# First tokens loaded alone, later loads held back, bias centring on ScalarE, tables later on GpSimd, and engine orders changed

**Trace summary.** One profiled execution on the slowest core, in us unless ns is written; L12 is line 12 of the kernel. 1 busy time (PEld: TensorE's weight loads), 2 busy tenths in 40 slices (PEclk: granted clock), 3 DMA queues, 4 the chain that ended last, 5 costly groups with the idle time before them and its releaser, 6 DMA issues.

```text
span 105.8 us, 1976 instructions; the slowest of 8 cores (104.6 to 105.8 us)
## 1 busy us (share of the span) xinstructions
PE 84.5 (80%) x651; PEld 62.1 (59%) x651; DVE 60.7 (57%) x213; ACT 61.3 (58%) x217; POOL 33.4 (32%) x89
## 2 busy tenths in 40 slices
PE   5986988988889888896797976887795789798820
PEld 3765875667757666574276534635544569497710
DVE  1065666676666765765196358538728905527672
ACT  3215557676576654753079549939949983454510
POOL 7773343420235324642500002301300501642510
PEclk9999999999999999999999999999999999999997
DMA  1988898000000000000000000000000000000001
GB/s 17 252 246 289 282 258 280 28 3 3 0 0 0 0 0 0 0 6 0 0 0 0 6 0 0 3 0 3 6 0 0 0 0 6 0 0 0 0 0 50
DMA packets 1606, 4.60 MB, mean 43 GB/s; under 512 B 182, under 2 KB 700, under 8 KB 1468
## 3 DMA queue, kind: packets, MB, share of 16 engines
q1 hardware_dynamic: 1440, 4.21, 13.7%
q10 hardware_dynamic: 156, 0.27, 1.1%
HBM read 4.34 MB, written 0.13 MB: 42 GB/s over the span
## 4 chain that ended last, share of the span: by engine, by line
PE 48%; DVE 23%; ACT 14%; issue 5%; DMA 4%; POOL 4%; DVEq 0%; POOLq 0%
PE psum L798 16%; PE psum L795 7%; ACT prob L719 6%; ACT ek L628 5%; PE psum L842 5%; DVE hT L416 4%; PE psum L948 4%; PE psum L967 4%; DMA own<-in_own 4%; DVE nkmax L421 3%; POOL rstd L337 3%; DVE negmax L507 3%; PE psum L1011 3%; DVE stats L492 2%; PE psum L954 2%
## 5 line engine op out<-in xcount | busy, mean ns | idle before, releaser
L719 ACT ACTIVATE prob<-psum,negmax 128x128 f32<-128x128 f32 x64 | 17.4, 423 | 9.0 <-DVE negmax L507 9.0
L507 DVE TENSOR_REDUCE negmax<-psum 128x4 f32<-128x512 f32 x16 | 10.3, 676 | 10.4 <-PE psum L948 10.4
L337 POOL TENSOR_TENSOR rstd<-mv,minus_half 128x1 f32<-128x1 f32 x9 | 5.0, 552 | 34.1 <-DVE mv L494 34.1
L267 POOL TENSOR_TENSOR rstd<-var,minus_half 128x1 f32<-128x1 f32 x12 | 6.6, 550 | 23.0 <-DVE var L392 23.0
L803 PE MATMUL psum<-fill 128*128 128x256 bf16 x77 | 11.9, 310 | 1.2 <-DVE fill L374 1.2
L628 ACT ACTIVATE ek<-psum,nkmax 128x128 f32<-128x128 f32 x12 | 4.4, 368 | 12.7 <-DVE nkmax L421 12.7
L954 PE MATMUL psum<-ident,prob 128*128 128x128 f32 x64 | 9.9, 278 | 1.1 <-ACT prob L719 0.7
L803 PEld LDWEIGHTS psum<-fill 128*128 128x128 bf16 x77 | 8.5, 112 | 3.7 <-DVE fill L374 1.2
L954 PEld LDWEIGHTS psum<-ident,prob 128*128 128x128 f32 x64 | 7.2, 141 | 2.5 <-ACT prob L719 2.5
L416 DVE TENSOR_SCALAR hT<-psum,own 128x128 f32<-128x128 f32 x12 | 4.9, 409 | 5.6 <-PE psum L795 5.6
L798 PE MATMUL psum<-w_layer,hT 128*128 128x128 f32 x24 | 5.9, 326 | 2.7 <-DVE hT L416 2.7
(11 more groups left out here) (130 smaller groups left out, 196.7 us busy)
## 6 DMA issues: line engine op xcount, KB each, us to landing
w_layer<-in_w_layer SPq DMA_DIRECT2D x1, 1024.0 KB, 8.9
w<-in_w SPq DMA_DIRECT2D x2, 512.0 KB, 15.1
row<-in_rows SPq DMA_DIRECT2D x1, 896.0 KB, 13.6
w_att<-in_w_att SPq DMA_DIRECT2D x1, 512.0 KB, 11.1
w_layer<-in_w_layer ACTq DMA_DIRECT2D x1, 256.0 KB, 4.6
w_layer<-in_w_layer SPq DMA_DIRECT2D x1, 256.0 KB, 6.0
own<-in_own SPq DMA_DIRECT2D x1, 144.0 KB, 4.3
context<-in_context SPq DMA_DIRECT2D x1, 128.0 KB, 9.6
```

The source lines that it names most:

```text
L267: pool.tensor_tensor(m.rstd[b][:, :], m.var[b][:, 1:2], m.minus_half[:, :], ALU.pow).then_inc(s.rstd_done[b], 1)
L337: pool.tensor_tensor(m.rstd2[b][:, :], m.mv[b][:, 1:2], m.minus_half[:, :], ALU.pow).then_inc(s.rstd2_done[b], 1)
L507: dve.tensor_reduce(m.negmax[b][:, HS * r:HS * r + HS], m.banks[b][:, r, :].rearrange("p (j n) -> p j n", j=HS), AX.X, ALU.max, negate=Tru ...
L719: last = act.activation(m.prob[b][:, h, :], m.banks[b][:, r, P * j:P * j + P], ACT.Exp, bias=m.negmax[b][:, h:h + 1])
```

**Old kernel.**

| what | before |
| --- | --- |
| time, median of 3 (lowest to highest) | 107.88 us (107.26 to 108.54) |
| the profiled execution's own time | 107.62 us |
| its span on the slowest core (all cores) | 105.8 us (104.6 to 105.8) |
| granted TensorE clock, all cores | 0.992 to 0.998 |
| TensorE matmul busy | 84.5 us (80%) |
| VectorE busy | 60.7 us (57%) |
| ScalarE busy | 61.3 us (58%) |
| GpSimd busy | 33.4 us (32%) |
| landing of `own` (144 KB) after its issue | 4.3 us |
| landing of the first layer's weights (256 KB) | 4.6 us |

**Task.**

```python
for l in range(6):
    h = layernorm(x, gamma[l], beta[l])
    q, k, v = split(h @ w_qkv[l], 3)
    q = softmax(q, axis=1)            # over tokens
    k = softmax(k, axis=2)            # over features
    context = einsum('bic,bjc->bij', k, v)
    x = einsum('bic,bij->bjc', q, context) @ w_out[l] + b_out[l] + x
x = layernorm(x_in + x)
y = layernorm(mha(x, x, causal) + x); y = layernorm(mha(y, ctx) + y)   # 16 heads of 8
y = layernorm(relu(y @ f_w1 + f_b1) @ f_w2 + f_b2 + y)
x = layernorm(x + y)
x = layernorm(x + relu(x @ w1[0] + b1[0]) @ w2[0] + b2[0])
```

**Modification.** The load of `own` is split: the first sequence's tokens go alone with a semaphore of their own, the second's tokens and the columns follow, and SyncE waits for those to land before it issues the remaining loads, in a new order with the third layer's weights by themselves. VectorE takes the first sequence's statistics on the first tokens alone. The centring of the output biases moves from VectorE (three instructions) to ScalarE (two). GpSimd makes the bf16 identity and the causal mask in half-steps 4 and 5, and makes the value columns after the power and the context heads of a half-step. ScalarE centres the later layers' weights in every second half-step and after the context. TensorE runs 20 instead of 24 matmuls on zeros ahead of its first wait, and issues the other sequence's scores ahead of the last weighted sum. The remaining moved lines are of `keep_warm` calls with a count of 0, or leave the order on the engine as it was.

```diff
...
 
 
 def sync_program(sp, m, s, a):
-    sp.dma_start(m.own[:, :], a.own).then_inc(s.own_in, 16)
+    sp.dma_start(m.own[:, 0:P], a.own[:, 0:P]).then_inc(s.tokens_in, 16)
+    sp.dma_start(m.own[:, P:], a.own[:, P:]).then_inc(s.own_in, 16)
+    sp.wait_ge(s.own_in, 16)
     sp.dma_start(m.w_layer[:, 1, :], a.w_layer[:, 1, :]).then_inc(s.w_second_in, 16)
-    sp.dma_start(m.w_layer[:, 2:, :], a.w_layer[:, 2:, :]).then_inc(s.w_layers_in, 16)
+    sp.dma_start(m.w_layer[:, 2, :], a.w_layer[:, 2, :]).then_inc(s.w_third_in, 16)
     sp.dma_start(m.context[:, :, :], a.context).then_inc(s.context_in, 16)
+    sp.dma_start(m.w_layer[:, 3:, :], a.w_layer[:, 3:, :]).then_inc(s.w_layers_in, 16)
     sp.dma_start(m.w_att[:, :, :], a.w_att).then_inc(s.w_att_in, 16)
     sp.dma_start(m.row[:, :, :], a.rows.to_broadcast([P, NROWS, P])).then_inc(s.rows_in, 16)
     sp.dma_start(m.w1[:, :, :], a.w1).then_inc(s.w1_in, 16)
...
         pool.memset(m.x_stats[b][:, 8:9], EPS_MOMENT).then_inc(s.eps_set, 1)
         pool.memset(m.stats[b][:, 6:8], 0.0).then_inc(s.eps_set, 1)
         pool.memset(m.stats[b][:, 8:9], EPS_MOMENT).then_inc(s.eps_set, 1)
-    pool.memset(m.ident_bf[:, :], 0.0).then_inc(s.ident_bf_set, 1)
-    pool.memset(m.mask[:, :, :], 0.0).then_inc(s.mask_set, 1)
-    pool.wait_ge(s.ident_bf_set, 1)
-    pool.affine_select(out=m.ident_bf[:, :], in_=m.ident_bf[:, :], compare_op=ALU.not_equal, fill=1.0, base=0,
-                       pattern=[[-1, P]], channel_multiplier=1).then_inc(s.ident_bf_set, 1)
-    pool.wait_ge(s.mask_set, 1)
-    pool.affine_select(out=m.mask[:, :, :], in_=m.mask[:, :, :], compare_op=ALU.is_ge, fill=MASKED, base=0,
-                       pattern=[[0, HS], [-1, P]], channel_multiplier=1).then_inc(s.mask_set, 1)
     pool.memset(m.pick[:, :, :], 0.0).then_inc(s.pick_set, 1)
     pool.wait_ge(s.pick_set, 1)
     pool.affine_select(out=m.pick[:, :, :], in_=m.pick[:, :, :], compare_op=ALU.not_equal, fill=1.0, base=0,
                        pattern=[[-1, DEPTH], [0, P]], channel_multiplier=1).then_inc(s.pick_set, 1)
     pool.wait_ge(s.half_set, 1)
+
+    def identity_half():
+
+        pool.memset(m.ident_bf[:, :], 0.0).then_inc(s.ident_bf_set, 1)
+        pool.wait_ge(s.ident_bf_set, 1)
+        pool.affine_select(out=m.ident_bf[:, :], in_=m.ident_bf[:, :], compare_op=ALU.not_equal, fill=1.0, base=0,
+                           pattern=[[-1, P]], channel_multiplier=1).then_inc(s.ident_bf_set, 1)
+
+    def causal_mask():
+
+        pool.memset(m.mask[:, :, :], 0.0).then_inc(s.mask_set, 1)
+        pool.wait_ge(s.mask_set, 1)
+        pool.affine_select(out=m.mask[:, :, :], in_=m.mask[:, :, :], compare_op=ALU.is_ge, fill=MASKED, base=0,
+                           pattern=[[0, HS], [-1, P]], channel_multiplier=1).then_inc(s.mask_set, 1)
 
     def power(b, l):
 
...
             centred_weights(k // 2 + 1)
         if first[1]:
             power(*first)
-        if k < 4:
-            value_columns(k // 2, k % 2)
         for b in range(B):
             j = k - (2 * CONTEXT_K + 1 + b)
             if 0 <= j < HS:
                 context_heads(b, j)
             if j == HS:
                 context_values(b)
+        if k < 4:
+            value_columns(k // 2, k % 2)
+        if k == 4:
+            identity_half()
+        if k == 5:
+            causal_mask()
         if k == 4:
             pool.wait_ge(s.own_in, 16)
             pool.tensor_scalar(m.bq_scaled[:, :], m.col[:, C_BQ:C_BQ + 2], SCALE, None, ALU.mult).then_inc(s.bq_scaled_set, 1)
...
 
     dve.memset(m.fill[:, :], 0.0).then_inc(s.fill_set, 1)
 
+    dve.wait_ge(s.tokens_in, 16)
+    dve.bn_stats(m.x_stats[0][:, 0:6], m.xin[:, 0, :]).then_inc(s.x_stats_done[0], 1)
+    dve.wait_ge(s.eps_set, 4 * B)
+    dve.wait_ge(s.x_stats_done[0], 1)
+    dve.bn_aggr(m.mv[0][:, :], m.x_stats[0][:, :]).then_inc(s.x_aggr_done, 1)
     dve.wait_ge(s.own_in, 16)
-    for b in range(B):
-        dve.bn_stats(m.x_stats[b][:, 0:6], m.xin[:, b, :]).then_inc(s.x_stats_done[b], 1)
-    dve.wait_ge(s.eps_set, 4 * B)
-    for b in range(B):
-        dve.wait_ge(s.x_stats_done[b], 1)
-        dve.bn_aggr(m.mv[b][:, :], m.x_stats[b][:, :]).then_inc(s.x_aggr_done, 1)
+    dve.bn_stats(m.x_stats[1][:, 0:6], m.xin[:, 1, :]).then_inc(s.x_stats_done[1], 1)
+    dve.wait_ge(s.x_stats_done[1], 1)
+    dve.bn_aggr(m.mv[1][:, :], m.x_stats[1][:, :]).then_inc(s.x_aggr_done, 1)
+
     def moments(b, l):
 
 
...
     def variance(b, l):
         dve.wait_ge(s.x_stats_done[b], l + 1)
         dve.bn_aggr(m.var[b][:, :], m.x_stats[b][:, :]).then_inc(s.var_done[b], 1)
-
-    def centred_bias():
-
-        dve.wait_ge(s.b_out_in, 16)
-        dve.bn_stats(m.b_stats[:, :], m.b_out[:, :]).then_inc(s.b_moments, 1)
-        dve.wait_ge(s.b_moments, 1)
-        dve.bn_aggr(m.b_mean[:, :], m.b_stats[:, :]).then_inc(s.b_moments, 1)
-        dve.wait_ge(s.b_moments, 2)
-        dve.tensor_scalar(m.b_outc[:, :], m.b_out[:, :], m.b_mean[:, 0:1], None, ALU.subtract).then_inc(s.b_outc_set, 1)
 
     def norm(b, l):
         dve.wait_ge(s.rstd_done[b], l + 1)
...
             features(*first)
         if second:
             weighted_queries(*second)
-        if k == 0:
-            centred_bias()
 
     def norm_moments(b, n, src):
 
...
 
     act.wait_ge(s.w_first_in, 16)
     weight_centers(0)
+    act.wait_ge(s.b_out_in, 16)
+    act.activation(m.b_outc[:, :], m.b_out[:, :], ACT.Copy, scale=-1.0 / P, accum_out=m.b_mean[:, :]).then_inc(s.b_moments, 1)
+    act.wait_ge(s.b_moments, 1)
+    act.activation(m.b_outc[:, :], m.b_out[:, :], ACT.Identity, bias=m.b_mean[:, :]).then_inc(s.b_outc_set, 1)
     for k, first, second in half_steps():
         if second:
             keys_exponential(*second)
...
             keys(*second)
             scaled_weights(*second)
             mix(*second)
+        context(*first)
         if k == 1:
             act.wait_ge(s.w_second_in, 16)
             weight_centers(1)
-        if 2 <= k < DEPTH:
-            act.wait_ge(s.w_layers_in, 16)
-            weight_centers(k)
-        context(*first)
+        if k % 2 == 0 and 2 <= k < 2 * DEPTH - 2:
+            act.wait_ge(s.w_third_in if k == 2 else s.w_layers_in, 16)
+            weight_centers(k // 2 + 1)
 
     def features(b, t, norm=None):
 
...
             pe.matmul(m.banks[b][:, bank, 2 * P:], m.fill[:, 0:P], m.fill[:, 0:2 * P], start=True, stop=True)
 
     pe.wait_ge(s.fill_set, 1)
-    keep_warm(1, 1, 24)
-    pe.wait_ge(s.own_in, 16)
+    keep_warm(1, 1, 20)
+    pe.wait_ge(s.tokens_in, 16)
     keep_warm(1, 1, 4)
     pe.wait_ge(s.ident_set, 2)
 
     def features(b, l):
         pe.wait_ge(s.xn_ready[b], l + 1)
         transpose(b, 1, m.xn[b][:, :], s.T_done[b])
-        pe.wait_ge((s.w_first_in, s.w_second_in)[l] if l < 2 else s.w_layers_in, 16)
+        pe.wait_ge((s.w_first_in, s.w_second_in, s.w_third_in)[l] if l < 3 else s.w_layers_in, 16)
 
     def project_keys(b, l):
         pe.wait_ge(s.hT_ready[b], l + 1)
...
         attend = first[1] == DEPTH
         if second:
             keys(*second)
+        context(*first)
         keep_warm(first[0], 3, 0)
-        context(*first)
         if second:
             residual(*second)
             mix(*second)
...
         weighted(b, t, 2)
         if before < CROSS:
             score_bases(other, before + 1)
+            scores(other, before + 1)
         weighted(b, t, 3)
-        if before < CROSS:
-            scores(other, before + 1)
 
     keep_warm(1, 3, 2)
     score_bases(0, SELF)
...
```

More of the change, by code:

```diff
@@ L85, in allocate @@
     m.b_outc = sb("b_outc", [DEPTH, P])
-    m.b_stats = sb("b_stats", [DEPTH, 6])
-    m.b_mean = sb("b_mean", [DEPTH, 2])
+    m.b_mean = sb("b_mean", [DEPTH, 1])
     m.pick = sb("pick", [DEPTH, DEPTH, P])
@@ L162, in by_batch @@
         return [[ctx.enter_context(nc.semaphore(f"{name}_{b}")) for b in range(B)] for name in names.split()]
-    (s.own_in, s.context_in, s.rows_in, s.b_out_in, s.w_first_in, s.w_second_in, s.w_layers_in) = single(
-        "own_in context_in rows_in b_out_in w_first_in w_second_in w_layers_in")
+    (s.tokens_in, s.own_in, s.context_in, s.rows_in, s.b_out_in, s.w_first_in, s.w_second_in, s.w_third_in, s.w_layers_in) = single(
+        "tokens_in own_in context_in rows_in b_out_in w_first_in w_second_in w_third_in w_layers_in")
     (s.w_att_in, s.w1_in, s.w2_in, s.stored) = single(
@@ L906, in tensor_program @@
             keep_warm(first[0], 3, 2)
+            keep_warm(first[0], 3, 4)
         if second:
             queries(*second)
-        if k == 0:
-            keep_warm(first[0], 3, 4)
         if k == 1:
@@ L1076, in tensor_program @@
     forward_out(1, 0)
-    keep_warm(1, 3, 0)
     forward_hidden(0, 1)
@@ L1080, in tensor_program @@
     forward_out(0, 1)
+    keep_warm(1, 3, 0)
     keep_warm(0, 3, 4)
@@ L1084, in tensor_program @@
     forward_features(1, 1)
+    forward_hidden(1, 1)
     keep_warm(0, 3, 0)
-    forward_hidden(1, 1)
     forward_out(1, 1)
```

**Effect.** Run time went down by 1.2%.

The changed kernel takes 107.0 us (median of 9 runs, 106.71 to 108.57) against 108.11 us for the kernel before, run beside it (107.26 to 109.69). The ratio is 0.9883, interval 0.9855 to 0.9912, so 1.2% faster. Forecast were 106.0 us from a first median of 107.88 us, about 1.9 us; won were about 1.3 us.

A forecast was written before the change was run, and what follows sets the result against it. The start's chain of waits, from the load of `own` through TensorE's matmuls on zeros and the bias centring, plus scores waiting between passes: 107.9 - 1.0 - 0.4 - 0.4 = 106.1, rounded to 106.0 us; range 105.1 to 107.1 us.

The forecast's parts named there:

- The first tokens land 1 to 2 us sooner: Start: `own` loaded alone, later loads held back, lands its first tokens 1 to 2 us sooner; not gained in full.
- Four fewer of the matmuls on zeros: TensorE's start: four fewer at mean 0.188 us end at 5.7 to 5.9 us; first transpose starts there, gaining about 1.0 us.
- The bias: 0.4 us: Before the first key maximum: without the centring, VectorE ends it at about 8.54 instead of 8.94 us, 0.4 us gained.
- The half-steps keep their pace: After the start: half-steps run at the same pace, so the 1.4 us won at the start carries through.
- the held loads: Loads issued later, and the later tables, have slack of several us and cost nothing.
- The attention passes: 0.4 us: Between passes: scores ahead of the last weighted sum come 0.30 us forward at three places; part given back, 0.4 us in all.

**Why the prediction was right, and where it was not.**

The kernel became faster because its slowest core reaches the first layer's first exponential sooner: at 8.23 instead of 8.99 us in the two profiles, 0.76 of the 0.9 us by which its span (first to last instruction) fell. From that exponential to the end every core takes about the same time, 96.73 us instead of 96.83 us on the mean. The largest single part comes from the new load of `own`, the first sequence's tokens ahead of the rest: with `own` loaded in one piece again, and no wait behind it, the slowest core's span was 0.8 us longer (106.0 against 105.2 us, averaged over executions), while with the split kept and only the wait left out it was 105.3 us. With the bias centring put back on VectorE it was 0.4 us longer (105.6 us), with the attention scores behind the last weighted sum again 0.1 us (105.3 us). These add to 1.3 us, which is about what the time won (1 less 0.9883, times 108.11 us); no run put back two of them at once. The changed kernel ran on another occasion than these runs, and the intervals of the ratios overlap, so the sizes of the parts rest on spans and traces and are good to a few tenths of a microsecond. The three single undos of load, centring and scores did run on one occasion, and there the order is the same: 106.0, 105.6 and 105.3 us.

The direction and the place were right, and 107.0 us lies within 105.1 to 107.1 us, at its upper edge. Point by point:

- *The first tokens land 1 to 2 us sooner.* In part: on the mean of the cores the first statistics start at 3.67 instead of 4.39 us, 0.72 us sooner, and the latest core's at 3.90 instead of 5.09 us.
- *Four fewer of the matmuls on zeros, with which TensorE starts, end at 5.7 to 5.9 us, the transpose starts there, and 1.0 us is gained.* This step failed. It took a mean of 0.188 us, but that mean mixes two paces, 0.213 and 0.109 us from start to start, and where both occur a smaller count removes matmuls of the fast one. On the slowest core of after all 24 ran at the slow pace and ended at 6.49 us; the 28 on the slowest core of before had ended at 6.44 us. The first transpose moved from 6.92 to 6.28 us, and six more matmuls on zeros behind it then held the first key matmul until 7.48 us, although its input was ready at 7.15 us. So that matmul moved from 7.72 to 7.48 us: 0.24 us for 1.0. The slow pace is that of the 1.2 GHz level: the same matmuls start 0.213 us apart where a granted clock of 0.50 is on record (from 8.4 us on one core of the run with `own` in one piece). The trace has no clock record ahead of the rise, so a granted clock printed as 1.00 there does not speak against it. The Trainium skill, "TensorE: Matmul & The Clock Gate", section "Wait — 56ns, not 53.3ns?", has back-to-back matmuls N columns / 1.2 GHz apart on the slow level and N / 2.4 GHz plus 2.5 ns on the fast one, an estimate of 0.213 and 0.109 us here; the trace agrees with both.
- *What the prediction left out:* VectorE had the first norm behind the second part of `own`. On three of eight cores that part was used only at 5.14 to 5.32 us, and the first norm started at 5.58 to 5.76 us although the first tokens were there by 3.9 us. With that norm moved ahead, and the second sequence's norm behind the first's gamma and beta step, the slowest span was 0.3 us shorter (104.9 us); the slowest core of that profile was then one whose 24 matmuls on zeros ended at 6.49 us. With four fewer matmuls on zeros the slowest span was 104.9 us too, but over three executions from 104.2 to 105.5 us, which settles nothing; its two slowest cores used the second part of `own` at 5.75 and 5.97 us. The two limits stand side by side.
- *The bias: 0.4 us.* Right. From first key matmul to first exponential the slowest core takes 0.75 instead of 1.27 us, most others 0.85 us, and up to 1.27 us again with the centring back on VectorE.
- *The half-steps keep their pace, the held loads and the tables made later on GpSimd cost nothing.* Right as far as seen: from the first exponential to the second sequence's norm after the sixth layer both kernels take 41.2 us on every core. No run put these back alone.
- *The attention passes: 0.4 us.* Mis-sized: 0.1 us. The scores do start 0.3 to 0.4 us sooner, but the last weighted sum now follows them, and its transposes and the division become the chain; it reaches the same point in 3.48 us that the old one reached in 3.50 us.

So a smaller gain on TensorE and in the passes explains what is missing; that 107.0 us still lies in the range owes to the range, 2.0 us wide, and not to these two terms. The forecast also took one core's profile for the start, while the metric follows the latest landing among eight. The slowest span varied from 105.3 to 106.9 us with `own` in one piece and from 104.9 to 105.7 us in the changed kernel, so the loads are probably worth more over many executions than the two profiles show; no trace of those executions shows it.

**What to carry to other kernels.**

When a metric is the slowest of several cores, look at the start of every core, and at what lands last on the unlucky one: subtracting an early common instant from each span shows at once whether the rest of the kernel matters. Before a load is made earlier, list what stands behind it in each engine's order, filler matmuls and waits for other loads included, because the gain ends at the first of them. A count of filler matmuls times their mean says little when the mean holds two paces: here 1.0 us was put on four fewer, and the slowest core's first key matmul came 0.24 us sooner.

**What was not expected of the hardware.**

The same matmuls on zeros, started at 1.19 us on every core, came at double pace from 4.24 us on one core and not before 7.15 us on another (0.213, then 0.109 us from start to start). The trace's records of the granted clock begin at just these instants, at 1.00; for the stretch before there is none, and the views print 1.00 for it. So at the start of these traces the pace of the matmuls tells the level of the clock, and the printed share does not. The Trainium skill's page "TensorE: Matmul & The Clock Gate", section "Part 1: The HAM clock gate (the "warmup" mystery)", says that the number of slow matmuls varies between runs of the same kernel; here it varies between cores of one execution.

A late load cost more than its lateness on one core. With `own` in one piece, the core that got it last, at 6.05 us, had TensorE idle for 0.75 and 1.20 us; then its granted clock was 0.50 from 8.27 to 11.68 us. From its first exponential to the end it took 97.2 us, where the cores of the changed kernel take 96.7 to 96.8 us.

Two loads issued 0.42 us apart on the same queue, 64 and 80 KB, were used 0.59 to 0.80 us apart on five cores and 1.44 to 1.77 us apart on three, in one execution and with few other loads under way. VectorE itself needs 0.51 to 0.52 us between the two uses, as the run with both in one load shows. No run isolated why.
